# Three narrow operands of a graph kernel's edge stage, widened from 16 and 33 rows to 128 with zeros below

**Trace summary.** How to read it: one execution, slowest core, us unless ns; L and a number is a source line. 1 busy time by engine, 2 the same in 40 slices (tenths; PEclk the granted TensorE clock), 3 DMA queues, 4 the chain that set the end, 5 groups by cost and what they waited for, 6 DMA issues and landing times. The chain is left out here.

```text
span 9073.7 us, 144104 instructions
## 1 busy us (share of the span) xinstructions
PE 8303.0 (92%) x45898; PEld 5300.0 (58%) x45898; DVE 3063.1 (34%) x5942; ACT 2262.1 (25%) x3688; POOL 1777.2 (20%) x1656
## 2 busy tenths in 40 slices
PE   2699999988998988999989799999999999999999
PEld 1476666666666666666666455555555555555554
DVE  5555555544554545555545400000111000011000
ACT  2344444433443434444434000000000000000000
POOL 2143434333333333333333000000000000000000
PEclk9677877776777777777777799999999999999999
DMA  4222222222222222222222487778778888888877
GB/s 124 69 77 79 76 73 76 73 66 62 73 75 68 74 67 67 74 75 75 73 68 70 160 281 272 273 274 281 272 272 287 292 291 290 291 292 292 281 257 236
DMA packets 759771, 1480.68 MB, mean 163 GB/s; under 512 B 117588, under 2 KB 148884, under 8 KB 759575
## 3 DMA queue, kind: packets, MB, share of 16 engines
q1 hardware_dynamic: 706376, 1370.45, 43.7%
q0 software_dynamic: 52352, 108.63, 4.7%
q10 hardware_dynamic: 946, 0.26, 0.0%
HBM read 1298.81 MB, written 180.32 MB: 163 GB/s over the span
## 5 line engine op out<-in xcount | busy, mean ns | idle before, releaser
L1351 PE MATMUL ps_a<-ring,table 128*128 128x448 fp8e4 x19208 | 3656.3, 353 | 43.0 <-DVE table L107 43.0
L1351 PEld LDWEIGHTS ps_a<-ring,table 128*128 128x128 f16 x19208 | 1881.9, 98 | 1793.6 <-DVE table L107 44.7
L660 POOL DMA_INDIRECT gathered<-u_source,plan x1576 | 1699.2, 1078 | 3070.3 <-PE ps_u L882 2449.7
L700 ACT CAST unit<-ps_c 128x490 fp8e4<-128x490 f32 (+1 forms) x2548 | 1656.3, 661 | 2578.4 <-PE ps_c L858 1703.3
L918 PEld LDWEIGHTS ps_m<-M_sb,z 128*128 128x128 f32 x9408 | 1590.0, 251 | 266.5 <-issue 246.7
L918 PE MATMUL ps_m<-M_sb,z 128*128 128x64 f32 x9408 | 1690.3, 339 | 0.0
L858 PE MATMUL ps_c<-cell_hot,lane_hot 128*128 128x490 f16 x2548 | 1163.3, 469 | 415.0 <-issue 414.8
L767 DVE TENSOR_TENSOR z<-ps_b,u 128x512 f32<-128x512 f32 x1184 | 811.9, 686 | 840.1 <-PE ps_b L891 433.0
L759 DVE TENSOR_SCALAR cell_hot<-iota_n,cell 128x490 f16<-128x490 f16 x2561 | 845.5, 354 | 677.8 <-PE ps_c L858 666.3
L1175 ACT COPY agg<-ps_a 128x448 f32<-128x448 f32 x196 | 104.3, 532 | 2930.3 <-PE ps_a L1351 2930.3
L1149 POOL COPY hst<-h 128x896 f32 x28 | 26.4, 944 | 3916.8 <-PE ps_t L1363 2463.0
(11 more groups left out here) (222 smaller groups left out, 3835.4 us busy)
## 6 DMA issues: line engine op xcount, KB each, us to landing
ring<-counts SPq DMA_DIRECT2D x392, 1848.0 KB, 7.2
ring<-counts SPq DMA_DIRECT2D x196, 1792.0 KB, 7.1
counts<-unit SPq DMA_DIRECT2D x196, 784.0 KB
dst_all<-dst_local SPq DMA_DIRECT2D x198, 256.0 KB
gathered<-u_source,plan POOLq DMA_INDIRECT x1576
window<-u_target SPq DMA_DIRECT2D x396, 32.0 KB
uv<-in_basisT SPq DMA_DIRECT2D x8, 792.0 KB, 5.1
basis<-basis_halves SPq DMA_DIRECT2D x198, 32.0 KB
```

The source lines that it names most:

```text
L660: pool.indirect_dma_start(gathered[q][:, i, :, :].rearrange("p s d -> p (s d)"), None, Us, bass.IndirectOffsetOnAxis(ap=T["plan"][:, at:at ...
L700: nc.scalar.copy(unit[q][:, :, BD * i:BD * i + n], got[:, :, 0:n], saturate=False).then_inc(S["emptied"], 1)
L1351: last = mm(ps_a[:, b, 0:BC].rearrange("p (u c) -> p u c", u=BU), table[n % 2][:, k, :], cells, start=(k == 0), stop=(k == TILES - 1))
```

**Timings so far.**

- time, median of 3 (lowest to highest): 9143.11 us (9075.43 to 9162.06)
- the profiled execution: its own time, its span: 9075.36 us, 9073.7 us
- busy, share of the span: TensorE, its weight loads: 92%, 58%
- busy: VectorE, ScalarE, GpSimd: 34%, 25%, 20%
- 1500 to 4500 us (edge stage): TensorE busy: 1323.99 + 1358.12 of 3000 us
- the same: VectorE, ScalarE busy: 768.26 + 788.74, 618.08 + 632.85 us
- the same: granted TensorE clock: 0.73
- 5100 to 9070 us (layers): granted clock, TensorE busy: 1.00, 1888.83 + 2054.60 of 3970 us

**Reference program.**

```python
h = relu(layernorm(x))
p1 = tanh(h @ pp_W1 + pp_b1) @ pp_W2 + pp_b2
inter = concat([p1[src], p1[dst]], -1)
inter = ((inter @ pi_W1 + pi_b1) @ pi_W2 + pi_b2) @ pi_W3      # (E, 64 * 8)
inter = inter.reshape(E, 64, 8)
i1 = einsum('ecb,eb->ec', inter, basis)                        # basis: (E, 8)
i1 = tanh(i1 @ ii_W1 + ii_b1) @ ii_W2 + ii_b2
x = x + segment_sum(i1, dst)
# then x += three GCN layers, x += LightGCN (3 propagations), x += GIN, each on relu(layernorm(x))
```

**Change tried.**

`pick` and the two `basis` buffers get 128 rows where they had 16, `bias_rows` and `bias_ones` 128 where they had 33. The rows past the real ones are zero: they are cleared once, before the loop, and the loads and writes reach the real rows only. The products take whole tiles, so all three now have 128 rows going into TensorE. SyncE's first load waits for the clearing of `basis`. The products' columns, their number and their order stay.

```diff
--- before.py
+++ after.py
@@ -143,11 +143,11 @@
             T["id_hi"] = esb("id_hi", [P, P], F16)
             T["id_lo"] = esb("id_lo", [P, P], F16)
             T["bases"] = esb("bases", [1, 2 * EGROUPS + 6], I32)
-            T["pick"] = esb("pick", [2 * NB, 4, P], F16)
+            T["pick"] = esb("pick", [P, 4, P], F16)
             T["row_node"] = esb("row_node", [P, 1], F32)
             T["row_scale"] = esb("row_scale", [P, 1], F32)
-            T["bias_rows"] = esb("bias_rows", [33, ET, D], F16)
-            T["bias_ones"] = esb("bias_ones", [33, P], F16)
+            T["bias_rows"] = esb("bias_rows", [P, ET, D], F16)
+            T["bias_ones"] = esb("bias_ones", [P, P], F16)
             prepare(nc, T, x, w, Us, Ud, dst_local, basis16, irregular)
             T["aggT"] = esb("aggT", [D + 1, NP + W], F32)
             edges(nc, T, A_units, Us, Ud, w, G)
@@ -345,6 +345,7 @@
             nc.vector.memset(T["bases"][:, 0:2], 0)
             nc.vector.memset(T["bases"][:, 2 + 2 * EGROUPS:], N_NODES)
             nc.vector.memset(T["bias_ones"][:, :], 0.0)
+            nc.vector.memset(T["pick"][:, :, :], 0.0)
             nc.vector.memset(T["plan"][:, ETILES:ETILES + ET], 0)
             nc.vector.memset(T["lane"][:, BQ * P:BQ * P + UB], -1.0)
             nc.vector.memset(T["cell"][:, BQ * P:BQ * P + UB], -1.0)
@@ -362,7 +363,7 @@
             ch(nc.vector.tensor_copy(pick_b[:, :], parity[0:2 * NB, :]))
             ch(nc.vector.tensor_scalar(pick_s[:, :], iota_p[0:2 * NB, :], NB - 0.5, 1.0 / LO - 1.0, ALU.is_gt, ALU.mult))
             ch(nc.vector.tensor_scalar(pick_s[:, :], pick_s[:, :], 1.0, None, ALU.add))
-            nc.vector.tensor_scalar(T["pick"][:, :, :].rearrange("r k p -> r (k p)"), pick_i[:, :, :, :].rearrange("r k h d -> r (k h d)"), pick_b[:, :], pick_s[:, :], ALU.is_equal, ALU.mult)
+            nc.vector.tensor_scalar(T["pick"][0:2 * NB, :, :].rearrange("r k p -> r (k p)"), pick_i[:, :, :, :].rearrange("r k h d -> r (k h d)"), pick_b[:, :], pick_s[:, :], ALU.is_equal, ALU.mult)
             nc.vector.memset(T["bias_ones"][0:1, :], 1.0)
             nc.vector.memset(T["bias_ones"][32:33, :], 1.0 / LO)
             ch(nc.vector.tensor_copy(block_f[:, :], iota_i[:, P + 1:P + 1 + BQ]))
@@ -542,7 +543,7 @@
         two = lambda f, n, *a: [f(f"{n}{q}", *a) for q in range(2)]
 
         spare = T["x"][:, :, :].rearrange("p k d -> p (k d)")
-        basis = two(sb, "basis", [2 * NB, EG], F16)
+        basis = two(sb, "basis", [P, EG], F16)
         u = [sb(f"u{i}", [P, 512], F32) for i in range(4)]
         z = [sb(f"z{i}", [P, 4, 512], F32) for i in range(3)] + [spare[:, 4 * EG:4 * EG + 2048].rearrange("p (b e) -> p b e", b=4)]
         dst_all = two(sb, "dst_all", [P, EG], F16)
@@ -560,7 +561,7 @@
         ps_w = ps("ps_w", [P, 2, W])
         ps_c = two(ps, "ps_c", [P, 512])
         aggT = T["aggT"]
-        S = {n: sem("e_" + n) for n in ("init from0 from1 to0 to1 loaded0 loaded1 placed0 placed1 rows0 rows1 u0 u1 u_out z_done m_done copied tanh0 tanh1 summed added "
+        S = {n: sem("e_" + n) for n in ("init rows_clear from0 from1 to0 to1 loaded0 loaded1 placed0 placed1 rows0 rows1 u0 u1 u_out z_done m_done copied tanh0 tanh1 summed added "
                                         "lanes cells counted emptied kept0 kept1 passed").split()}
 
         messages = G["messages"]
@@ -583,7 +584,7 @@
 
         def load_basis(eng, g, to, signal):
 
-            eng.dma_start(to[:, :], basis16[:, bass.ds(g * EG, EG)]).then_inc(signal, 16)
+            eng.dma_start(to[0:2 * NB, :], basis16[:, bass.ds(g * EG, EG)]).then_inc(signal, 16)
 
 
         base_of = lambda eng, g, h: eng.value_load(T["bases"][0:1, bass.ds(2 * g + 2 + h, 1)], min_val=0, max_val=N_NODES)
@@ -595,6 +596,8 @@
 
         @blk.sync
         def _(sp):
+            sp.wait_ge(S["rows_clear"], 1)
+
             def regular(sp):
                 def load(g, t, q):
                     bases = [base_of(sp, g, h) for h in range(2)]
@@ -727,6 +730,9 @@
 
         @blk.vector
         def _(dve):
+            nc.vector.memset(basis[0][:, :], 0.0)
+            nc.vector.memset(basis[1][:, :], 0.0).then_inc(S["rows_clear"], 1)
+
             def regular(dve):
                 nc.vector.memset(aggT[:, :], 0.0)
                 for q in range(2):
```

**Estimate beforehand.** The prediction took TensorE to mostly set the pace of the edge stage. From 9143 us it took 240 us for saved steps and 110 us for the clock, giving 8793 us, range 8200 to 8990.

**Effect.** Run time went down by 8.8%.

| | before | after |
|---|---|---|
| time, median of 10 | 9146.22 us (8971.55 to 9328.84) | 8240.5 us (8164.63 to 8309.99) |
| ratio, 95% interval | | 0.912 (0.906 to 0.917) |
| the profiled execution: time, span | 9075.36, 9073.7 us | 8270.89, 8269.2 us |

A forecast was written before the change was run, and what follows sets the result against it.

The forecast's parts named there:

- the first term: Edge stage: steps into and out of nine few-row products cost 1.6 us a group, 320 us, of which 240 counted.
- three quarters of it: Share of the 320 us of saved steps counted, 240 us, as some fall ahead of TensorE's waits for others.
- the second term: Edge stage: higher granted clock moves groups from 26.7 to 16.6 us; 200 us per tenth moved, 110 us counted.
- The rival: Edge stage: all groups lose the clock, 314 us more, 9457 us; slower by over 1% was given 0.06.

**Why it was faster, and where the prediction went wrong.**

**Main cause.** Products of few rows stood between products of full height, and each change of height cost TensorE about 0.1 us and 0.1 us again on the way back. Without those steps TensorE kept its clock through more groups: 106 of 195 ran wholly at 2.4 GHz instead of 51. The granted clock of the edge stage rose from 0.73 to 0.85 (1500 to 3000 us), and the time at 1.2 GHz within the stage fell from 2311 to 1096 us. The stage lost 799 us of its 4565.

- *The direction and the mechanism of the first term were right.* The prediction read steps of 0.31 us into and out of a 16-row product against 0.22 us between full ones. After the change they are 0.21. With 65 rows the steps were short and the kernel took 8348 us; with 64 rows they were long and it took 8958 us, no measurable gain over 9044. With 128 rows and a 16-row, 2-column product put ahead of each, it took 9359 us (part of that is the added products' own). So the height decides, not the number of busy rows. The Trainium skill says in "TensorEngine Tiling (Array Packing)", section "Tiling Modes", that changing the tiling mode drains TensorE, and its modes take 32, 64 or 128 rows. The border between 64 and 65 rows in these runs fits that; that a plain product of few rows changes the mode is an inference.
- *The size of the first term, 1.6 us a group (320 us), was a little low, and it was booked at the wrong place.* With the gathers left out and the clock at 1.00 in both, few rows against 128 took 7686.0 against 7314.75 us: 371 us, 1.9 us a group. Missing was that the block of float32 products behind a narrow product is slow too, 1.10 us against 1.00 (1.97 against 1.80 at 1.2 GHz). In the real kernel, though, the groups wholly at full clock became only 0.22 us shorter (16.92 to 16.70 us), since something else than TensorE's work sets their length there (without the gathers a group with 128 rows at full clock takes 14.4 us); "three quarters of it" was too much there. It paid in the groups that run partly at 1.2 GHz, where TensorE is behind: 2.83 to 2.44 us from one count to the next. Those that stayed so gave 292 us together; how much of that is steps saved and how much is less time at 1.2 GHz wasn't parted.
- *The step that failed was the second term.* The prediction had the clock as a possibility, priced at 200 us for every tenth of the groups that moved, and then took 110 us, half a tenth, without a reason in the rows. 55 of 195 groups moved, nearly three tenths, which is 483 us, and the others spent less time at 1.2 GHz as well. The price per tenth (20 groups x 10 us) was about right (here 8.8 us each); the number of groups wasn't. So 350 us were forecast and 906 measured, with the time still inside the range, near its lower end.
- *What the prediction hadn't looked at* is what goes with a fall of the clock. Two lengths of group, 16.6 and 26.7 us, at the same work said that each group either keeps the clock or loses it. In the trace before, ScalarE takes what TensorE signals around the bias product up to 7.8 us after the product's start, and VectorE was as late in the one group followed closely (7.3 us). In 83 of 195 groups ScalarE takes the first count behind the bias product over 5 us late, all 83 lose the clock, and they are the longest (27.4 us at the mean). After the change it is 23 groups. By number these 60 fewer are the 55 more at full clock and 5 of the rest: the groups that run partly at 1.2 GHz without such a delay were 61 and are 66. With the gathers left out there are no such delays and no fall at all, with few rows as with 128. So in these kernels no group lost the clock without the gathers, and the height changes make the worst kind frequent. That the late signals are the link between the two is argued from the order of events and not shown. The Trainium skill, "TensorE: Matmul & The Clock Gate", section "HAM oscillation — how this bites in real kernels", tells of a kernel that loses the clock at every wait for a transfer, the wait standing ahead of the fall. The falls here also come group after group, but in those 83 groups TensorE had idled only 1.2 us (the median) between the bias product and the fall, and the longer idle came with it and behind it.
- *The rival* in which TensorE, being faster, would wait more and lose the clock more often (9457 us) didn't come. TensorE's idle time in the stage is about the same, 455 against 441 us, but in shorter pieces: 12 are longer than 2.5 us, where there were 62.

**Open.** Why a denser stream meets fewer delays of over 5 us wasn't shown; the traces show that it does, while those of over 3 us became more (179 groups against 94). Nor is it shown what makes the other groups lose the clock, 61 before and 66 after, nor what the gathers do to the signals. Whether the rows themselves count a little is open as well: 65 rows had a ratio of 0.929 (0.917 to 0.940) and 128 rows 0.912 (0.906 to 0.917), timed on different occasions.

**What to carry to other kernels.**

Products of 16 to 64 rows between products of full height cost about 0.2 us each here that their own durations don't show; read it from the distances between starts, and widen with zero rows where the columns stay. Where a loop's steps come in two lengths at two granted clocks, count how many are of each kind and look for what stands ahead of a fall, since a small saving on TensorE may move steps from one kind to the other and be worth more than itself (here 906 us, where the saved steps alone gave 371 us in a kernel that kept its clock). A forecast for such a loop needs a wide lower side.

**What the runs showed of the hardware.**

- The change of height lies between 64 and 65 rows: 8958 against 8348 us for the whole kernel. A change costs 0.10 us at 2.4 GHz (0.31 against 0.21 us) and 0.11 to 0.13 us at 1.2 GHz (0.53 and 0.54 against 0.42 us), each way.
- What TensorE signals came 3 to 8 us after its start at other engines in many groups with gathers under way, and without them no wait of ScalarE was over 1.0 us (1500 to 3000 us). Leaving out the gathers took 19% off the kernel before, though GpSimd was busy only 20% of the span.
- The kernel before differed from chip to chip, 9523 us against 9044 us, more than within either (9491 to 9538, 8914 to 9119).
